# Identity products in five gaps of TensorE, a divided ternary down product, roots as powers on GpSimd, and a rearranged first chain

**Profiler page.** One profiled execution on the slowest core, in us unless ns is written; L12 is line 12 of the kernel. 1 busy time (PEld: TensorE's weight loads), 2 busy tenths in 40 slices (PEclk: granted clock), 3 DMA queues, 4 the chain that ended last, 5 costly groups with the idle time before them and its releaser, 6 DMA issues.

```text
span 665.9 us, 10971 instructions
## 1 busy us (share of the span) xinstructions
PE 567.0 (85%) x3690; PEld 408.7 (61%) x3694; DVE 469.8 (71%) x1046; ACT 308.8 (46%) x569; POOL 242.7 (36%) x225
## 2 busy tenths in 40 slices
PE   1777799979598899997999988897978899999990
PEld 1634467768377788883555645454535578888870
DVE  5789976796775476858777778678872477777750
ACT  2747322313232333552566645545536656666640
POOL 2667556646563523665200010010044003444433
PEclk9989889989787999996799999999989999999995
DMA  6222700000321000178353221200026894112220
GB/s 185 73 87 63 243 0 1 1 0 1 91 64 32 1 1 22 44 239 286 109 152 106 66 65 49 82 2 2 2 70 243 327 399 115 19 18 26 24 25 5
DMA packets 27404, 55.60 MB, mean 84 GB/s; under 512 B 4998, under 2 KB 19878, under 8 KB 24742
## 3 DMA queue, kind: packets, MB, share of 16 engines
q1 hardware_dynamic: 22886, 50.49, 23.1%
q0 software_dynamic: 4080, 4.22, 3.8%
q10 hardware_dynamic: 384, 0.20, 0.1%
HBM read 43.04 MB, written 15.51 MB: 88 GB/s over the span
## 4 chain that ended last, share of the span: by engine, by line
PE 24%; DMA 14%; DVE 11%; issue 5%; ACT 3%; POOL 2%; POOLq 1%; ACTq 1%; DVEq 0%
DMA out<-ys,xga 7%; PE bank L823 6%; DMA out<-ys,rows 5%; DVE small L1816 5%; PE bank L1086 4%; PE bank L1063 4%; PE bank L1036 4%; PE bank L817 3%; PE bank L1038 1%; PE bank L1065 1%; DMA out<-ys,xgc 1%; ACT PTa L1371 1%; POOL P3c L2235 1%; POOL rt L2175 1%; DVE XA L1845 1%
## 5 line engine op out<-in xcount | busy, mean ns | idle before, releaser
L1816 DVE TENSOR_REDUCE small<-bank 128x1 f32<-128x256 f32 (+3 forms) x256 | 107.6, 483 | 7.9 <-PE bank L1038 7.0
L1036 PE MATMUL bank<-Ks,Qs 96*128 96x256 bf16 (+3 forms) x256 | 66.7, 327 | 8.5 <-DVE small L1816 6.9
L2078 DVE TENSOR_TENSOR wl<-wall,wh 128x1024 fp32r<-128x1024 f32 x46 | 56.2, 1223 | 24.1 <-ACT wh L1517 22.9
L1063 PE MATMUL bank<-Qs,Ks 99*128 99x512 bf16 (+3 forms) x256 | 58.7, 306 | 1.6 <-ACT PTa L1371 1.2
L1371 ACT ACTIVATE PTa<-bank 128x512 f32<-128x512 f32 (+1 forms) x96 | 43.5, 530 | 32.5 <-PE bank L1065 30.3
L1371 ACT ACTIVATE PTb<-bank 128x512 f32<-128x512 f32 (+1 forms) x96 | 43.7, 530 | 27.8 <-PE bank L1065 27.4
L1038 PE MATMUL bank<-maskb,identb 128*128 128x128 bf16 x256 | 55.4, 234 | 0.0
L1063 PEld LDWEIGHTS bank<-Qs,Ks 99*128 99x128 bf16 x256 | 25.3, 99 | 43.5 <-issue 23.3
L1517 ACT CAST wh<-wall 128x1024 fp32r x46 | 48.0, 1043 | 3.9 <-issue 3.0
L1320 ACT ACTIVATE sg<-bank 128x512 f32<-128x512 f32 (+1 forms) x28 | 16.7, 598 | 70.0 <-PE bank L823 70.0
L2242 POOL TENSOR_TENSOR X<-X,XA 128x1024 f32<-128x1024 f32 x2 | 4.7, 2366 | 117.3 <-DVE XA L1856 117.3
(11 more groups left out here) (353 smaller groups left out, 1542.3 us busy)
## 6 DMA issues: line engine op xcount, KB each, us to landing
wall<-e_pack SPq DMA_DIRECT2D x8, 1536.0 KB, 9.4
Ks<-pieces SPq DMA_DIRECT2D x48, 128.0 KB, 2.7
Qs<-pieces SPq DMA_DIRECT2D x48, 128.0 KB, 2.7
stg<-w_pack SPq DMA_DIRECT2D x18, 256.0 KB, 2.8
pieces<-P SPq DMA_DIRECT2D x9, 512.0 KB, 5.3
wf<-t_pack SPq DMA_DIRECT2D x12, 256.0 KB, 2.7
sorted_rows<-blank_pack SPq DMA_DIRECT2D x1, 2967.0 KB, 13.4
xga<-sorted_rows SPq DMA_DIRECT2D x1, 1419.0 KB, 18.6
```

Of the source, the lines that this page charges most:

```text
L1036: nc.tensor.matmul(banks[b][:, o:o + w], Q[0:96, h, i * P:(i + 1) * P], K[0:96, h, 0:w], start=True, stop=False)
L1063: nc.tensor.matmul(banks[b][:, o:o + w], K[0:99, h, j * P:(j + 1) * P], Q[0:99, h, j * P:CH], start=True, stop=False)
L1816: last = nc.vector.tensor_reduce(mxv[:, i, h:h + 1], banks[b][:, o:o + w], AX.X, ALU.max, negate=True)
L2078: nc.vector.tensor_tensor(weight_part("l", i, half), wall[:, bass.ds(place + half * KC * EI, KC * EI)], weight_part("h", i, half).bitcast( ...
```

**Starting point.**

| | before |
|---|---|
| time, median of 3 (us) | 662.01 |
| profiled execution, its time (us) | 667.7 |
| profiled execution, its span (us) | 665.9 |
| mean granted TensorE clock | 0.941 |
| TensorE busy, share of the span | 567.0 us, 85% |
| VectorE busy | 469.8 us, 71% |
| ScalarE busy | 308.8 us, 46% |
| GpSimd busy | 242.7 us, 36% |

**Task.**

```python
x = L0_attn_x                                   # (2, 512, 256)
xn = layernorm(x)
x = x + gla_block(xn) + ternary_mlp(xn)
xn = layernorm(x)
x = x + rotary_attention(xn) + attention_and_moe(xn)

def ternary_mlp(x):
    gate, up = split(x @ ternary(w_gate_up).T)  # 2 x 1024 features
    h = silu(gate) * up
    hn = h * rsqrt(mean(h * h) + eps)
    return hn @ ternary(w_proj).T               # back to 256

def gla_block(x):
    xn = rmsnorm(x) ; q, k, v, g, decay = projections(xn)
    S = S * exp(decay) + k v  (a scan over 512 tokens) ; o = q . S
    x = x + (silu(g) * group_norm(o)) @ Wo
    xn2 = rmsnorm(x)
    return x + (silu(xn2 @ W1) * (xn2 @ W3)) @ W2
```

**Change tried.**

- Five places get `keep_clock(b, n)`: n products of the bf16 identity with itself, repeated to 512 columns, into a bank whose content is then overwritten. They stand before the first second-stage ternary product (10), between the gate and the up product of one ternary step in slot 24 (12), before the first down product of the second half's ternary MLP (24), before the last reduction of the linear attention (26), and before the first turned rows of the second half's gated MLP (12).
- The ternary down product takes the hidden rows as a high part (ScalarE's copy to fp32r) and a low part (VectorE's subtraction), two fp32r products in place of one fp32 product.
- The inverse roots of the ternary MLP, of both rms norms after the first layer's start, and of the second layer norm are one power on GpSimd (exponent -0.5) in place of the guess and Newton steps on VectorE. The ternary MLP's root and its use (`ss`, `ssx`) are two items.
- In the prologue ScalarE does one small activation ahead of the constants, the query copy moves behind the decay, and VectorE takes the first key copy; some low parts move from the prologue to slot 0, and the second update and scan come earlier on VectorE.

```diff
+            def keep_clock(b, n):
+
+                if b in held:
+                    pe.wait_ge(*held[b][0].upto(held[b][1]))
+                for _ in range(n):
+                    nc.tensor.matmul(banks[b][:], identb[:], identb[:].unsqueeze(1).broadcast_to([P, 4, P]), start=True, stop=True)
...
+                if i == 0 and stage == 1:
+                    keep_clock(b, 10)
...
+                    if s == WARM_UP and not gate:
+                        keep_clock(1, 12)
...
-                pe.wait_ge(*(hmr if kind == "ff" else alr).upto(s))
+                pe.wait_ge(*(flr if kind == "ff" else alr).upto(s))
                 if m == 0:
+                    if u == ("ff", 1):
+                        keep_clock(1, 24)
...
-                        terms = [(hm[:, r, t * P:(t + 1) * P], L0["wpr"][:, m, :].bitcast(F32))]
+                        terms = [(part[:, s % 2, t * P:(t + 1) * P], L0["wpr"][:, m, :]) for part in (L0["fh"], L0["fl"])]
...
             def reduce(g):
 
+                if g == N_GLA // 4 - 1:
+                    keep_clock(0, 26)
...
+                if (v, c, k) == ("xat", 1, 0):
+                    keep_clock(b, 12)
                 pe.wait_ge(*tok.upto((v, c)))
...
+                    nc.scalar.copy(L0["fh"][:, s % 2, :], hm[:, s % 3, :]).then_inc(*fhr.tick(s))
...
+            def mlp_low(s):
+                dve.wait_ge(*fhr.upto(s))
+                if s >= 2:
+                    dve.wait_ge(*y.upto(s - 2))
+                nc.vector.tensor_tensor(L0["fl"][:, s % 2, :], hm[:, s % 3, :], L0["fh"][:, s % 2, :].bitcast(F32), ALU.subtract)\
+                    .then_inc(*flr.tick(s))
...
+            def inverse_roots(key, n):
+
+                pool.wait_ge(*var.upto(key))
+                nc.gpsimd.tensor_tensor(small[:, 1, 0:n], small[:, 0, 0:n], minus_half.broadcast_to([P, n]), ALU.pow).then_inc(*inv.tick(key))
...
-                rsqrt(r, v, TPC, 4)
+                r = small[:, 1, 0:TPC]
+                dve.wait_ge(*inv.upto(("ff", c)))
...
+            act.wait_ge(s_x[0], 16)
+            nc.scalar.activation(hm[:, 2, 0:1], X[:, 0, 0:1], ACT.Copy, scale=1.0)
             act.wait_ge(s_const, CONSTS)
...
+                elif it == ("proj", 0, 2):
+                    dve.wait_ge(*mm.upto(("k", 0)))
+                    nc.vector.tensor_scalar(L0["KT"][:, 0:CH], banks[p_bank(0, 2)][:], HD ** -0.5, None, ALU.mult)\
+                        .then_inc(*dproj.tick(("k", 0)))
```

The order of the items:

```diff
-        PROLOGUE += [("sp", 0)] + low_at(0, 3) + pj(0, 4) + [("norm", 1, 1)] + pj(0, 5, 6) + low_at(0, 5, 6)
+        PROLOGUE += [("sp", 0)] + low_at(0, 3) + pj(0, 4) + [("norm", 1, 1)] + pj(0, 5, 6)
...
-        put(0, *low_at(0, 4), *tr(1, "x1", 0))
+        put(0, *low_at(0, 4, 5, 6), *tr(1, "x1", 0))
...
-            put(FF_SLOT[s], ("in", s), ("hm", s))
+            put(FF_SLOT[s], ("in", s), ("hm", s), ("fl", s))
...
-        put(22, ("ss", 0))
-        put(34, ("ss", 1))
+        put(22, ("ss", 0), ("ssx", 0))
+        put(34, ("ss", 1), ("ssx", 1))
+        WARM_UP = FF[FF_SLOT.index(24)]
...
-                if engine == "DVE" and it in (("upd", 0), ("scan", 0)):
+                if engine == "DVE" and slot < SW_AT and (op == "ss" or it == ("rms", 0, 0)):
+                    op = "first"
+                if engine == "DVE" and it in (("upd", 0), ("scan", 0), ("upd", 1), ("scan", 1)):
                     late = 0
+                if engine == "PE" and it == ("rep", 1):
+                    slot = 0
```

More of the change, by code:

```diff
@@ L170, in build @@
         ah_at = mlp_at + (2 + 3) * CH * 4
+        minus_half = small[:, 11, 63:64]
         QSX = at("QSX", [6, CH], F32, ah_at)
@@ L201, in build @@
         assert o1 <= o_w_at
+        m7, _ = plan([("fixed", [CH], F32), ("fh", [2, CH], F32R), ("fl", [2, CH], F32R)], o)
         m6, o2 = plan([("wf", [2, CH], F32), ("ab", [4, CH], BF16), ("sgn", [4, CH], BF16), ("scl", [2, CH], BF16),
                        ("tern", [2, CH], BF16), ("over", [2, CH], BF16), ("grp", [2, P], BF16)], o)
-        L0 = {**r0, **m0, **m1, **m2, **m3, **m4, **m5, **m6}
+        L0 = {**r0, **m0, **m1, **m2, **m3, **m4, **m5, **m6, **m7}
         slot_at = [region + 50176, region]
@@ L342, in build @@
         sqr = tally("hidden_square")
+        var = tally("variances_ready")
+        inv = tally("inverse_roots")
+        fhr = tally("ternary_hidden_high")
+        flr = tally("ternary_hidden_low")
         accr = tally("square_sum")
@@ L516, in build @@
         put(29, ("wo", 0, 1))
-        put(32, ("rms", 0, 0))
+        put(32, ("rms", 0, 0), ("rms", 0, 1))
         put(33, ("xat", 0, 0), ("xat", 0, 1))
@@ L523, in build @@
                 [("got", 1, 0)], [("got", 1, 1)],
-                [("wo", 1, 0)], [("wo", 1, 1)], [("rms", 1, 0)], [("xat", 1, 0)], [("xat", 1, 1)],
+                [("wo", 1, 0)], [("wo", 1, 1)], [("rms", 1, 0), ("rms", 1, 1)], [("xat", 1, 0)], [("xat", 1, 1)],
                 [("ln", 0, 1)], [("l1", 0, "x1", 0), ("l1", 0, "x1", 1)]]
@@ L536, in build @@
         put(SW_AT + SWO_AT[2], ("l1", 0, "xt", 0), ("l1", 0, "xt", 1))
-        LATE = {"PE": {}, "ACT": {"hm": 1}, "POOL": {"hm": 1, "read": 1},
-                "DVE": {"upd": 1, "scan": 1, "tern": 1, "hm": 1, "tr": 1, "proj": 1, "otok": 1, "wo": 1, "ss": 1, "got": 1, "xat": 1}}
+        LATE = {"PE": {}, "ACT": {"hm": 1}, "POOL": {"hm": 1, "read": 1, "ss": 1},
+                "DVE": {"upd": 1, "scan": 1, "tern": 1, "hm": 1, "fl": 1, "tr": 1, "proj": 1, "otok": 1, "wo": 1, "ss": 1, "ssx": 1, "got": 1, "xat": 1}}
         RANK = {"PE": ("rep", "in", "tern", "red", "out"), "ACT": ("in", "hm", "ternA"),
-                "POOL": ("read", "tern", "hm"), "DVE": ("tern0", "hm", "upd", "tern", "scan")}
+                "POOL": ("read", "tern", "hm"), "DVE": ("first", "tern0", "hm", "upd", "tern", "scan")}
         def order_of(engine):
@@ L864, in project @@
                 if j < 5:
-                    w, n, col, who, key = [("kg1", P, 0, lo, ("kg", 0, c)), ("q", P, 0, proj, ("q", c)), ("k", P, 0, proj, ("k", c)),
+                    w, n, col, who, key = [("kg1", P, 0, lo, ("kg", 0, c)), ("q", P, 0, proj, ("q", c)), ("k", P, 0, proj if c else dproj, ("k", c)),
                                            ("v", D, 0, lo, ("v", 0, c, 0, 1)), ("v", D, P, lo, ("v", 0, c, 1, 1))][j]
@@ L949, in square_sums @@
                 pe.wait_ge(*accr.upto(FF_STEPS * (c + 1) - 1))
-                claim(3, dproj, ("ss", c))
+                claim(3, var, ("ff", c))
                 for t in range(TPC):
@@ L992, in split_rows @@
             def split_rows(v, c, k, src, b):
+                key = (v, 0, c, k)
+                if (v, c, k) == ("xat", 1, 0):
+                    keep_clock(b, 12)
                 pe.wait_ge(*tok.upto((v, c)))
-                key = (v, 0, c, k)
                 claim(b, lo, key)
@@ L1279, in high, with query @@
                 ins.then_inc(*hi.tick(key))
+            act.wait_ge(s_x[0], 16)
+            nc.scalar.activation(hm[:, 2, 0:1], X[:, 0, 0:1], ACT.Copy, scale=1.0)
             act.wait_ge(s_const, CONSTS)
+            def query(c):
+                act.wait_ge(*mm.upto(("q", c)))
+                nc.scalar.copy(L0["QT"][:, c * CH:(c + 1) * CH], banks[p_bank(c, 1)][:]).then_inc(*proj.tick(("q", c)))
             def project(c, j):
@@ L1288, in project @@
                 elif j == 1:
-                    act.wait_ge(*mm.upto(("q", c)))
-                    nc.scalar.copy(L0["QT"][:, cs], banks[p_bank(c, 1)][:]).then_inc(*proj.tick(("q", c)))
-                elif j == 2:
+                    if c == 1:
+                        query(c)
+                elif j == 2 and c == 1:
                     act.wait_ge(*mm.upto(("k", c)))
@@ L1330, in mlp_high @@
                 else:
+                    if s >= 2:
+                        act.wait_ge(*y.upto(s - 2))
+                    else:
+                        act.wait_ge(*t_put.upto(PIECES[-1]))
+                    nc.scalar.copy(L0["fh"][:, s % 2, :], hm[:, s % 3, :]).then_inc(*fhr.tick(s))
                     if s >= 1:
@@ L1406, in _ @@
                         .then_inc(*decay.tick(("a", c)))
+                    if c == 0:
+                        query(c)
                 elif op == "silug":
@@ L1590, in norm_stats, with norm_squares @@
                     dve.wait_ge(*factors.upto(c))
+            def norm_squares(c):
+                v = small[:, 0, 0:2 * TPC]
+                stats(X, c)
+                tell(nc.vector.tensor_scalar(v[:, 0:TPC], mv[:, :, 1], EPS, None, ALU.add))
+                nc.vector.tensor_scalar(v[:, TPC:2 * TPC], mv[:, :, 1], 1.0 + EPS, EPS * EPS, ALU.mult, ALU.add)\
+                    .then_inc(*var.tick(("norm", c)))
             def norm_rows(layer, c):
+                if layer == 1:
+                    dve.wait_ge(*inv.upto(("norm", c)))
                 r1, r2 = small[:, 1, 0:TPC], small[:, 1, TPC:2 * TPC]
@@ L1676, in mlp, with ff_squares @@
```

(59 more changed lines are left out.)

**Predicted.** TensorE was taken to bound the ternary MLP, with VectorE becoming the second bound. The terms 8+4+4+1+3+1-2 = 19 us off 662 gave 643 us, range 632 to 655.

**Effect.** Change in run time: +1.3%.

The changed kernel takes 673.86 us (median of 10, 665.83 to 676.24) where the kernel before takes 664.18 us (median of 10, 658.4 to 672.03): a ratio of 1.0133, with a 95% interval from 1.0086 to 1.018. It is slower by 1.3%, about 9 us. A gain of 19 us to 643 us had been forecast. The profiled execution of the changed kernel took 674.12 us with a span of 672.3 us. Every ratio here compares executions of both kernels that were run together and leaves out the few slow ones, so it differs a little from the quotient of two medians.

A forecast was written before the change was run, and what follows sets the result against it.

The forecast's parts named there:

- the last term of the sum: Cost of the fills: 84 identity products, 20 us in all, most falling in waits; the 2 us that do not are subtracted.
- The strongest way to no gain: VectorE, 11 us more, holds the MLP's pace; fills delay ready work; about 656 us. Within 2% got chance 0.28.
- The clock: Fills in TensorE's waits: 4 us at 131 to 137 us with the power, 1 at 30 us, 4 at 180 us.
- the gap (with the root): At 131 to 137 us, TensorE mostly waits for VectorE's root chain; power on GpSimd and filled clock give 4 us.
- 1 us at 30 us: Stretch at 30 us, where TensorE works at clock 0.66 after waiting for others; filling gives 1 us.
- 4 us after the last reduction: Waits of 5.0 and 4.6 us and the stretch at 180 us, clock 0.60; filled, 4 us come back.
- The wait of 4.6 us: TensorE's wait before the last rows, one of two whose filling was to bring back 4 us of clock.
- The divided down product: Ternary MLP: 128 records fall from 32.4 to 15.1 us on TensorE, 17 us less, of which 8 us counted.
- The discount: Only 8 of the 17 us counted, because the subtraction adds 11 us to VectorE, which becomes the second bound.
- The roots on GpSimd: Power on GpSimd: part of the 4 us at 131 to 137 us, and 3 us for the other norms' roots.
- The first chain: The first chain, at the kernel's start, was to give 1 us.

**Why the prediction was wrong.**

**The main cause: a fill that waits for a bank.** The kernel got slower because the 24 identity products ahead of the second half's first ternary down product write a bank that a later scan on VectorE still reads. TensorE stands 8.82 us for that scan, then works 7.80 us on the fill, and its next useful product starts at 146.0 us; in the kernel before it started at 136.9 us. VectorE in turn stands 11.2 us behind it. With this one fill left out the kernel takes 663.2 us (ratio 0.9975 to the kernel before, against 1.0133 for the whole change). With the same fill in a free bank it takes 662.8 us (0.9955). With the fill alone added to the kernel before, that kernel takes 673.9 us (1.0135, 4 executions), all of the measured loss.

**The step that failed** is the last term of the sum: that most of the 20 us of identity products fall in waits and only 2 us of them do not. They had been taken to be as long as the waits they fill, and for the 24 before the second half's first down product that was sound: in a free bank they take 5.36 us and end 1.17 us before the wait does. What was not asked is when they can start. The diff has the answer: the fill waits for the holder of its bank, and in TensorE's order the holder of bank 1 was the scan of slot 23, which VectorE does only after the very read that TensorE is waiting for. The term was -2 us. This one fill measured -10.5 us, the difference between the changed kernel and the one without it, and all five together -14.5 us (ratio 1.0133 with them, 0.9914 without any), with what they give back in clock already counted. The first fill has the same fault in small: it waits 4.0 us for VectorE, takes 4.45 us for 10 products at the lower clock, and puts the first second-stage ternary product at 36.51 us, 34.22 us in the kernel before, although VectorE's part of its input is there 0.7 us earlier. In the execution without the fill of 24 the same ten products ran at the upper clock, 2.33 us, and the ternary product came at 34.09 us.

**The strongest way to no gain** had been named as VectorE holding the ternary MLP at its old pace and fills that stand in front of work that is ready sooner, with a chance of 0.28 for a time within 2%, where the 1.3% lie. The first of these did not happen: the pace improved. The second was right in direction and wrong in size, 656 us: it charged half the fills their length and no wait.

**The clock.** The prediction counted on some 4 us in the gap (with the root), 1 us at 30 us and 4 us after the last reduction. In the gap, where the fill can start in time, the granted clock is 1.00 against 0.66 in the ten us from 130 us, and the 25th scan comes 1.8 us sooner after the first down product; of the whole time 0.2% is left, within the noise. After the last reduction the 4 us did not come back. In the changed kernel the 26 products take 5.79 us and fall in the wait ahead of the reduction, of which 1.3 us are left. Then TensorE still waits 2.1 us for the rms norm's rows, and the gated MLP, which starts at 195.92 us, runs at the lower clock again. The granted clock was 0.57 in its ten us, 0.60 in those of the kernel before:

```profile
190.00:200.00 10.00, 7.83 (x30) 6.65 (x27) 2.81 (x7) 4.00 (x7) 5.00 (x6) 0.57 0.22 61
```

From the last scan of the linear attention to the gated MLP's first product it takes 9.75 us with this fill and 9.86 us in the kernel with no fills. The wait of 4.6 us that had been read before the last rows was two waits, 2.4 us before the first half's rows at 179 us and 2.3 us before the second half's at 220 us; 12 identity products cover the second. The kernel with no fill at all takes 658.6 us (0.9914) and is not slower than those with four or five. So the clock that a fill keeps is worth little here. After the last reduction the likely reason, which no run isolates, is that TensorE idles again before the products that the fill was meant for.

The Trainium skill, "TensorE: Matmul & The Clock Gate", section "Wait — 56ns, not 53.3ns?", states 426.7 ns from start to start for 512 columns at the lower clock and 215.7 ns at the upper. The trace agrees within 5%: 24 products of 512 columns take 5.36 us in the free bank, 223 ns each, and the 10 of the first fill 4.45 us, 445 ns each.

**The divided down product**, counted as 8 us, is worth nothing here: 658.6 us with it, 658.1 us without it (0.9914 and 0.9903). Without fills, the pace per slot improved by 0.78 us (scans 3.04 us apart in place of 3.82), 3.8 us over the first half; the 17 us taken off TensorE are 1.06 us for each of the 16 steps. All of it was given back in the gap, where VectorE waits 2.7 us for ScalarE's high copy with other work ready behind it, and the second half's scans did not come closer. The discount had been put down to VectorE's 11 us of added work. What the trace shows is VectorE's order: from 92 to 175 us it stands 7.2 us, in six waits, for the high copy, and not at all where the product is undivided.

**The roots on GpSimd** were counted as part of 4 us in the gap and 3 us elsewhere. The power itself takes 1.05 us, but it waits in GpSimd's order. In the ternary gap the variances are there at 127.73 us, the power starts at 133.21 and the result is used at 134.29, 6.6 us; in the kernel before, the chain on VectorE took 4.5 us, from 130.55 to 135.06. At the rms norm before the gated MLP the last VectorE step ends at 185.41 us and the power is used at 191.15 us, 5.7 us in place of 2.2 in the kernel before. The prediction took a short operation for a short wait. Later the roots may well give the 3 us: from the first score to the first expert down product the profiled kernels with GpSimd roots need 231.3 to 234.2 us, those with VectorE roots 235.2 to 239.6 us. But two of the latter have the same program in that stretch and still lie 3.8 us apart, so this is a hint and no more. No run isolates it against the order of before.

**The first chain** was counted as 1 us; the second scan starts 4.1 us earlier with the fills out, 2.0 us of which are left at the 13th scan and nothing at the gated MLP's first product (183.05 us, 182.84 in the kernel before).

Without the fills the whole change is 0.9% faster, some 6 us of the 19 forecast. They do not lie where they were forecast, in the first 210 us. The profiled execution with no fills is 1.0 us ahead at the first score, 1.9 us at the first expert down product, and gets the rest in the last stretch, whose length differs between executions. Where the 6 us come from stays open.

**What to carry to other kernels.**

A filler instruction is an instruction with operands: before counting it as free, ask which reader its target bank waits for, and whether that reader comes before or after what the engine is waiting for anyway. Give it a target that is surely free, and compare it with no fill at all: a clock kept up is worth only the work on the path that follows, and nothing if the engine idles once more before that work. When a step is moved to a less busy engine, take its delay from that engine's queue at that moment, not from its duration.

**What the runs showed of the hardware that was not expected.**

- The spans of single profiled executions differ in their last stretch: from the start of the last expert down product to the end it is 16.1 us in the kernel before (649.8 to 665.9), 11.7 in the changed one, and 8 to 14 in the others, behind the same adding stores of results. It is shortest, 7.9 us, in the kernel with no fills. So a profile's span alone can mislead by several us; at the start of the first expert down product the changed kernel is 10.3 us behind the one of before. The rows (count, then durations in ns, first and last start), of before and then of the changed kernel:

```profile
L823 PE MATMUL bank<-wall,hT x184: 377/379/478, 537.3 to 649.8; 128*128 x184
```

```profile
L841 PE MATMUL bank<-wall,hT x184: 377/379/478, 547.6 to 660.6; 128*128 x184
```

- The busy sum of TensorE is no measure of a faster product: the 128 records of the divided down product sum up to 16.5 and 15.8 us, 32.3 us together, and the undivided ones to 32.4 us, though the pace per step fell by 0.78 us. In the changed kernel a product of 0.28 us starts every 0.12 us, and the overlap is counted in both groups.

```profile
L841 PE MATMUL bank<-wpr,fh 128*128 128x256 f32 x64 | 16.5, 291 | 0.0
L841 PE MATMUL bank<-wpr,fl 128*128 128x256 f32 x64 | 15.8, 280 | 0.0
```
